# One pool of eight PSUM banks, handed on one by one, and an order that stays in one tiling

**Profile.** One profiled execution on the slowest core, in us unless ns is written; L12 is line 12 of the kernel. 1 busy time (PEld: TensorE's weight loads), 2 busy tenths in 40 slices (PEclk: granted clock), 3 DMA queues, 4 the chain that ended last, 5 costly groups with the idle time before them and its releaser, 6 DMA issues.

```text
span 3873.9 us, 96861 instructions
## 1 busy us (share of the span) xinstructions
PE 3777.4 (98%) x40328; PEld 3061.6 (79%) x40328; DVE 2494.0 (64%) x4784; ACT 1861.3 (48%) x3681; POOL 2488.1 (64%) x3156
## 2 busy tenths in 40 slices
PE   6799999999999999999999999999999999999997
PEld 4577888888888888888888888888888888888875
DVE  5666666666666666666666666666666666666652
ACT  2344554454454454454454455455445445545542
POOL 5766666666666666666666666666666666666631
PEclk8899999999999999999999999999999999999999
DMA  5112111111111111111111121121121111111100
GB/s 165 55 35 69 42 62 56 56 63 50 61 63 45 62 66 45 63 67 42 63 69 42 62 69 42 63 69 42 63 69 42 63 66 45 63 58 53 63 7 9
DMA packets 87089, 221.53 MB, mean 57 GB/s; under 512 B 8263, under 2 KB 53635, under 8 KB 70275
## 3 DMA queue, kind: packets, MB, share of 16 engines
q1 hardware_dynamic: 86658, 215.34, 16.1%
HBM read 164.92 MB, written 50.39 MB: 56 GB/s over the span
## 4 chain that ended last, share of the span: by engine, by line
PE 95%; DVE 2%; ACT 1%; POOL 1%; issue 0%; DMA 0%; SPq 0%; DVEq 0%; POOLq 0%; ACTq 0%
PE ps L804 12%; PE ps L813 11%; PE ps L661 10%; PE ps L681 9%; PE ps L783 9%; PE ps L639 8%; PE ps L746 8%; PE ps L724 7%; PE ps L667 4%; PE ps L619 4%; PE ps L759 3%; PE ps L716 3%; PE ps L773 3%; PE ps L691 2%; PE ps L793 1%; ACT prob L911 1%
## 5 line engine op out<-in xcount | busy, mean ns | idle before, releaser
L1070 POOL TENSOR_TENSOR chunks<-v_windows,xT 128x560 f32<-128x560 f32 (+1 forms) x384 | 872.5, 2298 | 564.0 <-DVE xT L1212 562.5
L1237 DVE TENSOR_REDUCE nmax_pair<-ps 128x16 f32<-128x1920 f32 (+2 forms) x320 | 714.1, 2232 | 258.9 <-PE ps L681 158.3
L911 ACT ACTIVATE prob<-ps 120x1024 f32<-120x1024 f32 (+2 forms) x768 | 630.1, 889 | 239.9 <-PE ps L724 239.8
L1065 POOL TENSOR_TENSOR chunks<-rest,k_windows 128x512 f32<-128x512 f32 (+1 forms) x384 | 552.0, 1452 | 59.4 <-DVE rest L1178 26.1
L804 PE MATMUL ps<-xT,w_up 128*128 128x256 f32 x2048 | 490.7, 388 | 0.0
L813 PE MATMUL ps<-w_down,held 128*128 128x256 f32 x2048 | 453.1, 379 | 3.6 <-DVE held L1283 3.6
L1191 DVE TENSOR_REDUCE held<-chunks 128x80 f32<-128x560 f32 (+1 forms) x384 | 296.0, 771 | 234.9 <-POOL chunks L1070 234.9
L804 PEld LDWEIGHTS ps<-xT,w_up 128*128 128x128 f32 x2048 | 381.5, 191 | 62.8 <-issue 1.8
L813 PEld LDWEIGHTS ps<-w_down,held 128*128 128x128 f32 x2048 | 384.3, 190 | 54.7 <-DVE held L1283 4.9
L1191 DVE TENSOR_REDUCE xT<-chunks 128x32 f32<-128x512 f32 (+1 forms) x384 | 296.6, 773 | 153.7 <-POOL chunks L1065 149.5
L681 PE MATMUL ps<-held 32*128 32x256 f32 (+2 forms) x8192 | 375.3, 314 | 20.4 <-DVE nmax_pair L1237 7.7
(11 more groups left out here) (145 smaller groups left out, 6688.3 us busy)
## 6 DMA issues: line engine op xcount, KB each, us to landing
k_windows<-passed_on SPq DMA_DIRECT2D x64, 1024.0 KB, 4.6
v_windows<-passed_on SPq DMA_DIRECT2D x64, 1024.0 KB, 4.9
x<-in_x SPq DMA_DIRECT2D x64, 256.0 KB, 2.9
passed_on<-rest SPq DMA_DIRECT2D x64, 256.0 KB, 2.0
passed_on<-held SPq DMA_DIRECT2D x64, 256.0 KB, 2.1
out<-x SPq DMA_DIRECT2D x64, 256.0 KB, 2.2
y<-in_ctx SPq DMA_DIRECT2D x64, 120.0 KB, 2.7
w_up<-in_up SPq DMA_DIRECT2D x1, 1024.0 KB, 6.2
```

The costliest lines, as they stand in the source:

```text
L911: last = nc.scalar.activation(prob_of(seq, L, g)[0:keys, :, col:col + qs], ps[0:keys, first:first + 4, n * qs:(n + 1) * qs], ACT.Exp, scal ...
L1065: last = nc.gpsimd.tensor_tensor(chunk_of(c).rearrange("p (j d) -> p j d", d=D), q_row, window("k", (b + first) * D, (D, n), (1, D)), ALU. ...
L1070: last = nc.gpsimd.tensor_tensor(chunk_of(c).rearrange("p (h i j) -> p h i j", i=HD, j=WINDOW), window("v", b * D + first * HD, (HD, n), ( ...
L1237: nc.vector.tensor_reduce(dst, src, AX_X, ALU.max, negate=True).then_inc(emptied[b], 1)
```

**Old kernel.**

| | before |
|---|---|
| time, median of 3 runs | 3878.29 us |
| profiled execution: time / span | 3875.61 us / 3873.9 us |
| instructions | 96861 |
| TensorE matmul busy | 3777.4 us (98%) |
| TensorE weight load busy | 3061.6 us (79%) |
| VectorE / ScalarE / GpSimd busy | 2494.0 us (64%) / 1861.3 us (48%) / 2488.1 us (64%) |
| mean granted clock of TensorE | 0.988 |
| chain that ended last, TensorE's share | 95% |

**Computes.**

```python
ln = lambda x: (x - x.mean(-1)) / sqrt(x.var(-1) + 1e-5)
rms = lambda x, w: x * rsqrt((x * x).mean(-1) + 1e-6) * w
def attention(q_in, kv_in, Wq, Wk, Wv, Wo, mask):      # biases in the first two
    q, k, v = heads(q_in @ Wq.T), heads(kv_in @ Wk.T), heads(kv_in @ Wv.T)
    a = softmax(where(mask, q @ k.T * 16 ** -0.5, -inf))
    return merge(a @ v) @ Wo.T
x = x + attention(ln(x), ln(x), ..., mask=abs(i - j) <= 3)
x = x + attention(ln(x), ctx_1024, ..., mask=True)
y = ln(x)
z = y + attention(rms(y, n1), rms(y, n1), ..., mask=j <= i)
h = rms(z, n2)
g = softmax(h @ gate.T); ew, _ = top_k(g, 2); ew = ew / (sum(ew) + 1e-9)
x = x + z + (silu(h @ up.T) @ down.T) * sum(ew)
```

**Change tried.**

- The four single banks and the place of four become one pool of eight. A row-tiled fill takes banks 4 to 7 or banks 0 to 3 when all four are empty; any other part takes one bank, from the half with the fewest empty ones.
- Each bank has its own `filled` and `emptied` semaphore. In a row-tiled fill, the reader takes the four banks one by one: four reductions on VectorE for one, and on ScalarE four exponentials (eight in the third causal fill) in place of one for each group of heads (two, four in the third), each handing its bank on.
- The planner prefers a TensorE part of the layout that the array is in, as long as its priority is within 165 us of that of the first that fits. Its estimates, delays and the weight of seniority are other numbers.
- In the causal `max` the mask is written first and the scores are added to it; before it was the other way round.
- The four buffers for exponentials become two twice as large, each taken by one fill for two groups of heads.

```diff
 SLOT = 32
 VW = HD + 1
-PROBS = 4
-SINGLES = 4
-QUADS = 1
+PROBS = 2
+BANKS = 8
+
+HALVES = ((4, 5, 6, 7), (0, 1, 2, 3))
...
-PLACES = {"lane": LANES, "single": SINGLES, "quad": QUADS, "prob": PROBS, "k_window": 1, "v_window": 1, "chunks": 1}
+PLACES = {"lane": LANES, "prob": PROBS, "k_window": 1, "v_window": 1, "chunks": 1}
...
-DIVIDE, REJOIN = 0.3, 0.2
-
-SENIORITY = 35.0
-
-DELAY = {("down", None, "PE"): 65, ("project", 2, "PE"): 40, ("scores", 1, "PE"): -10, ("shift", 1, "PE"): -20,
-         ("turn_ctx", None, "PE"): -65, ("turn_out", 0, "PE"): -20, ("untangle", 1, "PE"): 15,
-         ("up", None, "PE"): 55, ("project", 2, "ACT"): 5, ("values", 1, "ACT"): 20, ("gate", None, "DVE"): 25,
-         ("project_out", 0, "DVE"): -35}
+DIVIDE, REJOIN, CHANGE = 0.33, 0.2, 0.1
+
+STAY = 165.0
+
+SENIORITY = 88.0
...
+        empty = set(range(BANKS))
...
+        def whole_half():
+            return next((half for half in HALVES if empty.issuperset(half)), None)
+
+        def fits(p):
+            wanted = Counter(kind for kind, _ in p.takes)
+            return (len(empty) >= wanted["single"] and (not wanted["quad"] or whole_half()) and
+                    all(len(free[kind]) >= k for kind, k in wanted.items() if kind in free))
+
+        def take(kind):
+            if kind in free:
+                return free[kind].pop(0)
+            if kind == "quad":
+                banks = whole_half()
+            else:
+                halves = [[b for b in half if b in empty] for half in reversed(HALVES)]
+                banks = min((half for half in halves if half), key=len)[:1]
+            empty.difference_update(banks)
+            return banks
+
+        def next_in_line(e, divided):
+            first = None
+            for entry in ready[e]:
+                if first and entry[0] > first[0] + STAY:
+                    break
+                p = parts[entry[2]]
+                same = e != "PE" or DIVIDED.get(p.name) == divided
+                if (same or not first) and fits(p):
+                    if same:
+                        return entry
+                    first = entry
+            return first
...
+                    for kind, use in p.gives:
+                        if kind not in free:
+                            banks = self.slot[kind, n, use]
+                            for r, b in enumerate(banks):
+                                t = end - p.busy * (len(banks) - 1 - r) / len(banks) + p.lag
+                                events.setdefault(round(t, 4), []).append(("empty", b, None))
...
+                def banks(name, seq, args):
+                    for b, n in fills[name, seq, args]:
+                        if n:
+
+                            pe.wait_ge(emptied[b], n)
+                    return [b for b, _ in fills[name, seq, args]]
...
-                        first = SINGLES + 4 * (b - SINGLES)
-                        for n, (m, e, r) in enumerate((m, e, r) for m, e, r in HEADS if m in ms):
-                            rows, place = slice(32 * r, 32 * r + 32), n // 4
-                            last = nc.tensor.matmul(ps[:, first + r, place * keys:(place + 1) * keys],
-                                                    qT[s][e][rows, m, tb * P:(tb + 1) * P], kT[s][rows, m, 0:keys],
-                                                    start=(place == 0), stop=(place == 2 * len(ms) - 1),
-                                                    tile_position=(32 * r, 0), skip_group_check=True)
+                        to = banks(name, seq, args)
+                        count = 2 * len(ms)
                         if L == CAUSAL:
                             for slab in range(4):
                                 for r in range(4):
                                     rows = slice(32 * r, 32 * r + 32)
-                                    to = ps[:, first + r, 0:2 * len(ms) * keys].rearrange("p (g k) -> p g k", k=keys)
                                     later = mask_rows[rows, slab, 32 * slab:P].unsqueeze(1)
-                                    last = nc.tensor.matmul(to[:, :, tb * P + 32 * slab:(tb + 1) * P],
-                                                            pick_rows[rows, slab, :],
-                                                            later.to_broadcast([32, 2 * len(ms), P - 32 * slab]),
-                                                            start=False, stop=True, tile_position=(32 * r, 0),
-                                                            skip_group_check=True)
-                        last.then_inc(filled[b], 1)
+                                    of_heads = ps[:, to[r], 0:count * keys].rearrange("p (g k) -> p g k", k=keys)
+                                    nc.tensor.matmul(of_heads[:, :, tb * P + 32 * slab:(tb + 1) * P],
+                                                     pick_rows[rows, slab, :],
+                                                     later.to_broadcast([32, count, P - 32 * slab]),
+                                                     start=(slab == 0), stop=False, tile_position=(32 * r, 0),
+                                                     skip_group_check=True)
+                        for n, (m, e, r) in enumerate((m, e, r) for m, e, r in HEADS if m in ms):
+                            rows, place = slice(32 * r, 32 * r + 32), n // 4
+                            last = nc.tensor.matmul(ps[:, to[r], place * keys:(place + 1) * keys],
+                                                    qT[s][e][rows, m, tb * P:(tb + 1) * P], kT[s][rows, m, 0:keys],
+                                                    start=(L == CROSS and place == 0), stop=True,
+                                                    tile_position=(32 * r, 0), skip_group_check=True)
+                            if place == count - 1:
+                                last.then_inc(filled[to[r]], 1)
...
                                                         kT[s][rows, m, key0:key0 + keys],
                                                         qT[s][e][rows, m, q0:q0 + qs], start=False, stop=True,
                                                         tile_position=(32 * r, 0), skip_group_check=True)
-                        last.then_inc(filled[b], 1)
+                                if n == len(unit) - 1:
+                                    last.then_inc(filled[to[r]], 1)
                     elif name == "values":
...
+                        before = plan.before["prob", seq, (L, u)] if u < 2 else None
+                        if before:
+
+                            L2, m2 = before[1]
+                            (b2, n2), = fills["values", before[0], (L2, m2)]
+                            act.wait_ge(filled[b2], n2 + 1)
+                        kb = score_units(L)[u][0][1]
+                        key0, keys, q0, qs, col = key_blocks(L, T, C)[kb]
+                        for r, (b, n) in enumerate(fills[name, seq, args]):
+                            act.wait_ge(filled[b], n + 1)
+                            src = ps[0:keys, b, :].rearrange("p (g q) -> p g q", q=qs)
+                            for m in (u,) if u < 2 else range(2):
+                                of_pair = src if u < 2 else src[:, 2 * m:2 * m + 2]
+                                last = nc.scalar.activation(prob_pair(seq, L, m)[0:keys, :, r, col:col + qs], of_pair,
+                                                            ACT.Exp, scale=SCALE)
+                            last.then_inc(emptied[b], 1)
...
+                        for r, (b, n) in enumerate(fills[name, seq, args]):
+                            dve.wait_ge(filled[b], n + 1)
+                            heads = slice(4 * r + 2 * ms[0], 4 * r + 2 * ms[-1] + 2)
+                            src = ps[:, b, 0:2 * len(ms) * keys].rearrange("p (g k) -> p g k", k=keys)
+                            nc.vector.tensor_reduce(nmax[s][:, tb, heads], src, AX_X, ALU.max,
+                                                    negate=True).then_inc(emptied[b], 1)
```

More of the change, by code:

```diff
@@ L92, in setup_parts, with part @@
     out = []
-    def part(name, args, engine, busy, after, lag=None):
-        out.append(Part(name, args, engine, busy, LAG[engine] if lag is None else lag, tuple(after), (), ()))
+    def part(name, args, engine, busy, after, takes=(), gives=(), lag=None):
+        out.append(Part(name, args, engine, busy, LAG[engine] if lag is None else lag, tuple(after), tuple(takes),
+                        tuple(gives)))
         return name, args, engine
@@ L100, in setup_parts @@
     part("zeros", (), "SP", 0.6, [], lag=2.5)
-    tables = part("derive", ("tables",), "PE", 1.0, [])
-    part("derive", ("tables",), "DVE", 1.4, [tables])
+    banks = [("single", ("derive", (n,))) for n in range(2)]
+    tables = part("derive", ("tables",), "PE", 1.0, [], banks)
+    part("derive", ("tables",), "DVE", 1.4, [tables], (), banks)
     part("derive", ("pick",), "DVE", 0.9, [])
@@ L149, in sequence_parts @@
             for w in "kvq":
```

(107 more changed lines are left out.)

43 lines of the change are left out of this document (27 added, 16 removed).

**After the run.** The edit saved 1.7% of the run time.

The kernel with the change takes 3813.84 us (median of 4 runs, 3811.82 to 3815.08) against 3878.18 us in the same session: ratio 0.9832, 95% interval 0.9815 to 0.9849, or 64 us less. The forecast was 3740 us, within 3675 to 3805. The direction holds; the gain is less than half of the forecast one.

A forecast was written before the change was run, and what follows sets the result against it. TensorE, busy 98% of the span, was taken to set the end. 3878 us less 158 for fewer visits plus 25 for waits and signals gave about 3745; the forecast was 3740 us, within 3675 to 3805.

The forecast's parts named there:

- TensorE's own stream sets the time: Whole span: TensorE is busy 98% and has no idle time between the ends, so only shortening its stream counts.
- price of a visit: TensorE's visits to a tiled layout: about 0.45 us each, from 0.1 us either side and 0.25 us of idle weight load.
- count of visits saved: TensorE's order per sequence: eleven visits to a tiled layout become five or six, so five and a half fewer.
- forecast saving of 158 us: TensorE over 64 sequences: 5.5 fewer visits at 0.45 us save 2.5 us a sequence, 158 us in all.
- 25 us put on waits and signals: Ten row-tiled fills a sequence: three more waits and signals each cost 0.04 us a fill, 25 us in all.
- smaller reader instructions: Reads of filled banks: four reductions for one, four exponentials for two, on engines far from full; no cost summed.
- counter-case: Back-to-back fills catch up with readers: 1.2 us lost five times a sequence, time about 4130 us; slower given 0.08.
- both ends: Filling and emptying of the pipeline at the run's start and end: may move by 10 us either way.

**Why the prediction was right in direction and too large.**

- **The forecast that TensorE's own stream sets the time was right.** Between 240 and 3600 us it is idle for 3 us before, where the prediction had no idle time, and for 20.5 us after, both less than 1%, and over the whole span the time fell by what its stream lost: it is busy 77 us less and idle 13 us more.
- **The main cause of the measured gain is the order of TensorE's parts, in which fewer visits to a divided layout are made.** A visit is a stretch in which TensorE works in a divided layout, between whole-array parts. With the old order, its four single banks and its one place of four put back and all else as changed, the kernel takes 3900.5 us, against 3813.8 us with the new order; the new order has 251 visits fewer (446 for 697). A visit's price was shown by cutting 322 pairs of divided parts with a float32 matmul: 4020.6 us against 3953.5 us with the same matmuls inside whole-array stretches, 0.208 us each. By that price, 251 x 0.208 = 52 us is the largest single part of the 87 us.
- **The price of a visit was the larger error.** It was put at 0.45 us: 0.1 us at either side, which was read rightly from the spacing of whole-array matmuls, and 0.25 us inside, taken from 0.33 us in which the weight load stands idle. Those 0.25 us aren't there: the 0.20 us of the sides is the price. As the traces read, the idle time of the weight load is the same interval seen from the other queue, and it was counted twice: a float32 load of about 0.2 us, which elsewhere runs ahead of its matmul, starts together with it there. The Trainium skill, "TensorEngine Tiling (Array Packing)", Key Properties, says that changing the tiling mode drains TensorE. The trace agrees, in that a change costs time: two instructions take 0.63 us between divided parts and 0.43 us where the layout stays.
- **The count of visits saved was too large.** Five and a half a sequence were forecast, and 251 / 64 = 3.9 came. Two places to fill let two fills stand together, hardly more: of the 446 visits, 133 hold one part, 307 two and 6 more than two. The forecast saving of 158 us was 5.5 x 0.45 x 64; with the measured 3.9 and 0.208 it would have been 52 us. The prediction's sum came to 3745 us, and it gave no reason for the 5 us between that and its 3740 us.
- **The 25 us put on waits and signals came near to the measured cost of the pieces without the order (21 us, 3900.5 for 3879.2 us) by luck, as the cost arises in another way.** A fill takes as long with four waits and signals as with one (1.19 and 1.20 us). The smaller reader instructions, which the prediction put at nothing as their engines are far from full, are what shows: four reductions hold the banks for 2.48 us where one held them for 2.29, and the next fill starts 0.15 us behind them in both cases. Two such places give 0.22 of the 0.41 us that a sequence loses; the others weren't followed to a reader. The Trainium skill, "TensorE: Matmul & The Clock Gate", The cost: per-tile semaphore tail, gives about 26 ns for each signal on completion. No such length shows in TensorE's stream here.
- **The counter-case didn't come, but a wait that the prediction didn't have did.** The counter-case was that fills put back to back would catch up with their own readers, 1.2 us five times a sequence. No fill waits for such a reader between 240 and 3600 us. In its place a `max` fill behind a `scores` fill takes a bank that the feed-forward part `up` has just used and VectorE is still reading: 0.35 us once a sequence, 20.5 us in all. Before, no whole-array part could hold these four banks; this wait is a price of the single pool.
- **The start was left out of the sum.** The prediction allowed 10 us either way for both ends, and the start alone gave 19: the fifth sequence reaches `down`, its last TensorE part, at 448.4 us instead of 467.2. Without the preference for the layout it comes at 444.2 us, and with the old order in the new program at 468.9 us. So it comes with the new order, by its other numbers or its pool; which of the two wasn't tried. The granted clock between 150 and 200 us was 0.86 before and 0.96 after, so a part of it may be the clock; the two weren't separated.

Put together for one sequence in the steady state, as an estimate: four visits fewer give 0.83 us, a short wait of the old order that is gone about 0.13 us (four transposes took 0.69 us ahead of a `max` fill that waited, and 0.56 us ahead of a fill that didn't), masks first 0.05 us (which the runs don't tell from nothing), and the new wait takes 0.35 us back. That is 0.66 us of the 0.74 us measured; the rest is open. Over the whole run the steady state makes 41 us, the start 19 and the tail 4.

**What to carry to other kernels.**

Price a change of layout by the spacing of the same instructions beside it and away from it, and don't add the idle time that the weight load shows for the same moment: by these traces it is one gap on two queues. When banks are put in one pool, look which reader holds the bank that the next fill takes; and when a read is cut in pieces so that banks come free sooner, its sum grows, and the last bank comes free later (2.48 us after the first reduction starts, where it was 2.29). An order fixed ahead of time hangs on all of its numbers: with one of them, the preference for the layout, set to zero, this kernel took 3948.6 us, 135 us more than with all and 70 us more than before.

**What the hardware showed that was not expected.**

- A visit to a divided layout costs 0.21 us among float32 matmuls and 0.09 us where the whole-array work between two visits is one small bf16 matmul (322 of each).
- A part divided by columns is no dearer ahead of one divided by rows: the values of a causal attention take 2016.16 - 2013.42 = 2.74 us ahead of a row-tiled fill, and in the kernel before 2.74 us ahead of whole-array work (1980.78 to 1983.52).
- A reduction of 128 x 1920 elements out of four banks takes 2.16 us, and four of 480 elements out of one bank each take 2.35 us from the start of the first to the end of the last. The profile gives each of the four about 0.67 us, but they overlap.
